# Projections and transposes of an attention kernel in 64-row tiles, and PSUM as four equal places

**Trace summary.** How to read it: one execution, slowest core, us unless ns; L and a number is a source line. 1 busy time by engine, 2 the same in 40 slices (tenths; PEclk the granted TensorE clock), 3 DMA queues, 4 the chain that set the end, 5 groups by cost and what they waited for, 6 DMA issues and landing times. The chain is left out here.

```text
span 1084.1 us, 22071 instructions
## 1 busy us (share of the span) xinstructions
PE 1033.0 (95%) x7427; PEld 675.5 (62%) x7427; DVE 915.7 (84%) x1546; ACT 745.6 (69%) x1709; POOL 582.8 (54%) x918
## 2 busy tenths in 40 slices
PE   7899999999999999999999999999999999999895
PEld 5566666666666666666666666666666666666563
DVE  5988888988888888888889888888988888898967
ACT  5667667666676666676676667667666766766777
POOL 5355655555565455556555556655555565554364
PEclk9999999999999999999999999999999999999998
DMA  5255565445556545555654455565445556554542
GB/s 163 57 126 130 129 146 125 117 107 129 133 125 147 119 110 119 127 127 133 147 126 113 108 128 127 133 148 124 114 111 126 132 127 147 122 123 113 118 113 78
DMA packets 74209, 134.07 MB, mean 124 GB/s; under 512 B 26864, under 2 KB 36848, under 8 KB 74096
## 3 DMA queue, kind: packets, MB, share of 16 engines
q1 hardware_dynamic: 73520, 132.26, 51.6%
q10 hardware_dynamic: 576, 0.39, 0.2%
HBM read 21.17 MB, written 2.36 MB: 22 GB/s over the span
## 5 line engine op out<-in xcount | busy, mean ns | idle before, releaser
L746 DVE TENSOR_SCALAR_CACHE_REDUCE tile<-ps_s 128x1024 f32<-128x1024 f32 x512 | 608.5, 1222 | 137.7 <-PE ps_s L984 132.2
L576 ACT ACTIVATE tile<-tile,neg_max 128x640 f32<-128x640 f32 (+7 forms) x512 | 396.2, 774 | 206.7 <-POOL tile L407 206.4
L984 PE MATMUL ps_s<-ks,qs 64*128 64x512 f32 x3072 | 425.9, 409 | 6.0 <-DVE tile L746 4.0
L407 POOL TENSOR_SCALAR_AFFINE_SELECT tile<-tile 128x128 f32<-128x128 f32 x512 | 149.6, 293 | 449.3 <-DVE tile L746 446.9
L984 PEld LDWEIGHTS ps_s<-ks,qs 64*128 64x128 f32 x3072 | 269.7, 185 | 125.9 <-issue 61.7
L1038 PE MATMUL ps_x<-pt,vs 128*64 128x256 f32 (+1 forms) x2560 | 270.2, 361 | 1.1 <-issue 1.1
L755 DVE STREAM_TRANSPOSE stage<-tile 128x640 f32<-128x640 f32 (+3 forms) x256 | 255.2, 1025 | 0.0
L1038 PEld LDWEIGHTS ps_x<-pt,vs 128*64 128x64 f32 x2560 | 175.0, 137 | 107.9 <-issue 35.8
L997 PE MATMUL ps_x<-ident,tile 128*128 128x128 f32 x640 | 117.3, 290 | 22.6 <-ACT pt L624 11.9
L997 PEld LDWEIGHTS ps_x<-ident,tile 128*128 128x128 f32 x640 | 69.1, 140 | 103.2 <-issue 51.8
L918 PE MATMUL ps_x<-xs,ws 128*128 128x512 f32 x381 | 119.0, 421 | 0.1
(11 more groups left out here) (92 smaller groups left out, 576.7 us busy)
## 6 DMA issues: line engine op xcount, KB each, us to landing
pt<-stage SPq DMA_DIRECT2D x512, 120.0 KB, 2.5
pt<-stage SPq DMA_DIRECT2D x512, 88.0 KB, 2.1
rb<-recips SPq DMA_DIRECT2D x64, 256.0 KB, 4.1
y<-in_L_attn_x SPq DMA_DIRECT2D x3, 512.0 KB, 8.2
out<-y SPq DMA_DIRECT2D x3, 512.0 KB, 3.2
pt<-in_L_attn_Wkv SPq DMA_DIRECT2D x2, 384.0 KB, 6.7
pt<-in_L_attn_x SPq DMA_DIRECT2D x2, 256.0 KB, 4.6
wos<-in_L_attn_Wo SPq DMA_DIRECT2D x1, 512.0 KB, 7.2
```

Source lines behind the costliest of these rows:

```text
L407: pool.affine_select(out=block_of, in_=block_of, compare_op=ALU.is_ge, fill=fill, base=0, pattern=[[-1, P]], channel_multiplier=1).then_in ...
L576: act.activation(cols, cols, ACT.Exp, bias=neg_max[:, at:at + 1], scale=-1.0, accum_out=sums[:, p % 2, a, t:t + 1]).then_inc(s_exp, 1)
L746: dve.tensor_scalar(tile[:, at, :], ps_s[scores_at(p, t, a)][:, :], -SCALE, None, ALU.mult, ALU.min, accum_out=neg_max[:, at:at + 1]).then ...
L984: ins = mm(ps_s[scores_at(p, t, a)][:, c * HALF:(c + 1) * HALF], qs[rows, p % 2, qh, t * P:(t + 1) * P], ks[rows, p % 2, kh, c * HALF:(c + ...
```

**Starting point.**

| | before |
|---|---|
| time, median of 3 runs | 1086.66 us |
| span of the profiled execution | 1084.1 us |
| TensorE matmul busy (PE) | 1033.0 us, 95%, 7427 instructions |
| TensorE weight loads busy (PEld) | 675.5 us, 62% |
| VectorE busy (DVE) | 915.7 us, 84%, 1546 instructions |
| ScalarE busy (ACT) | 745.6 us, 69%, 1709 instructions |
| GpSimd busy (POOL) | 582.8 us, 54% |
| clock granted to TensorE | 9 tenths or more in all but the last of 40 slices |

**Reference program.**

```python
q = (x @ Wq).reshape(B, N, H, Dh).transpose(0, 2, 1, 3)
kv = x @ Wkv                                  # k and v alike
s = jnp.einsum('bhid,bhjd->bhij', q * scale, k)
gm = jnp.max(s, axis=-1, keepdims=True)       # over all keys, the masked ones too
p = jnp.where(causal_mask, 0.0, jnp.exp(s - gm))
out = jnp.einsum('bhij,bhjd->bhid', p, v) / (jnp.sum(p, axis=-1, keepdims=True) + EPS)
y = out.transpose(0, 2, 1, 3).reshape(B, N, H * Dh) @ Wo + bo
x = layernorm(x + y)                          # then the feed-forward part and layernorm again
```

**Patch.** All TensorE work except P*V is issued as pairs of 64-row tiles. A projection of q or k (128 rows deep, 2 halves of 512 columns, 3 terms, so 6 matmuls) becomes 12 matmuls in two passes: in the first, rows 0 to 63 add to one bank and rows 64 to 127 to the other; in the second they change places. v and the output projection are split alike. A 128x128 transpose becomes two, of 64 rows each, whose moving tile is a 64x64 identity, into two banks.

PSUM becomes four two-bank places that scores and all side work share, by the tables ORDER and FOLLOWS. So ScalarE takes q, k, v and the output each in one instruction of 1024 columns and the turned steps in three groups (0 and 1, 2, 3). `ot` is doubled, `full_k` holds 1024 columns, and every engine has a new written-out order.

```diff
-TURNED_IN = {0: ((0, 1),), 1: ((0, 1),), 2: ((0,), (1,)), 3: ((0,), (1,))}
+GROUPS = ((0, 1), (2,), (3,))
+NPLACES = 4
+FOLLOWS = {
+    ("scores", 0, 0,): (("scores", 6, 0,), 1),
+    ("scores", 0, 1,): (("scores", 7, 0,), 1),
+    ("scores", 1, 0,): (("pv", 2,), 2),
+    ("scores", 1, 1,): (("scores", 7, 1,), 1),
+    ("scores", 2, 0,): (("q",), -1),
+    ("scores", 2, 1,): (("scores", 1, 1,), 0),
+    ("scores", 3, 0,): (("out",), 2),
+    ("scores", 3, 1,): (("v",), 0),
+    ("scores", 4, 0,): (("group", 0,), 0),
+    ("scores", 4, 1,): (("scores", 3, 0,), 0),
+    ("scores", 5, 0,): (("group", 1,), 0),
+    ("scores", 5, 1,): (("scores", 4, 0,), 0),
+    ("scores", 6, 0,): (("group", 2,), 0),
+    ("scores", 6, 1,): (("scores", 4, 1,), 0),
+    ("scores", 7, 0,): (("pv", 0,), 0),
+    ("scores", 7, 1,): (("scores", 6, 1,), 0),
+    ("q",): (("scores", 0, 0,), 1),
+    ("k",): (("scores", 2, 1,), 1),
+    ("v",): (("scores", 1, 0,), 0),
+    ("out",): (("scores", 0, 1,), -2),
+    ("group", 0,): (("scores", 2, 0,), 0),
+    ("group", 1,): (("scores", 3, 1,), 0),
+    ("group", 2,): (("k",), -1),
+    ("pv", 0,): (("scores", 5, 0,), 0),
+    ("pv", 1,): (("scores", 5, 1,), -1),
+    ("pv", 2,): (("pv", 1,), 0),
+}
...
-        ot = sb("ot", [P, N])
+        ot = sb("ot", [P, 2, N])
-        full2 = sb("full2", [P, HALF])
+        full_k = sb("full_k", [P, N])
-        ps_s = [psum(f"ps_s{n}", [P, N]) for n in range(NSCORES)]
-        ps_x = [psum(f"ps_x{n}", [P, HALF]) for n in range(NSHARED)]
+        places = [psum(f"ps{n}", [P, N]) for n in range(NPLACES)]
...
+            low, high = slice(0, DH), slice(DH, P)
+            across = (((low, 0), (high, 1)), ((high, 0), (low, 1)))
+
+            def turn_group(p, g):
+                place = place_for(("group", p, g))
+                drained(("group", p, g))
+                pe.wait_ge(s_exp, SLOTS * p + 2 * GROUPS[g][-1] + 2)
+                n = 0
+                for a in range(2):
+                    for t in GROUPS[g]:
+                        for j in range(t + 1):
+                            for h, rows in enumerate((low, high)):
+                                out_cols = place[:, h * HALF:(h + 1) * HALF].rearrange("p (q c) -> p q c", q=2)
+                                ins = turn(out_cols[:, :, n * 32:n * 32 + 32],
+                                           tile[rows, slot_of(p, t, a), j * P:(j + 1) * P], ident[rows, rows])
+                            n += 1
+                ins.then_inc(s_group, 1)
+
+            def project_qk(p, what, n):
...
+                for m, (wh, xh) in enumerate(terms):
+                    for rows, c in across[n]:
+                        cols = slice(c * HALF, (c + 1) * HALF)
+                        ins = mm(place[:, cols], ws[rows, "qk".index(what), wh, r * P:(r + 1) * P],
+                                 xs[rows, b % XSLOTS, xh, cols], start=(n == 0 and m == 0), stop=(n == 1 and m == 2))
+                ins.then_inc(s_side[what] if n == 0 else s_proj[what], 1)
...
+            def project_out(p, n):
...
+                for rows, c in across[n]:
+                    ins = mm(place[:, c * HALF:(c + 1) * HALF], wos[rows, p % PAIRS, :],
+                             ot[rows, p % 2, c * HALF:(c + 1) * HALF], start=(n == 0), stop=(n == 1))
+                ins.then_inc(s_side["out"] if n == 0 else s_out, 1)
...
+            for k in range(ALL_PAIRS):
+                scores(k, 0, 0)
+                scores(k, 0, 1)
+                scores(k, 1, 0)
+                scores(k, 1, 1)
+                if k < LAST:
+                    project_qk(k + 1, "q", 0)
...
+                if k < LAST:
+                    project_qk(k + 1, "q", 1)
...
+                if k >= 2:
+                    project_out(k - 2, 0)
+                project_values(k, 0)
+                if k >= 2:
+                    project_out(k - 2, 1)
+                project_values(k, 1)
+                scores(k, 2, 0)
+                scores(k, 2, 1)
+                scores(k, 3, 0)
+                scores(k, 3, 1)
+                turn_group(k, 0)
+                if k < LAST:
+                    project_qk(k + 1, "k", 0)
...
+                if k < LAST:
+                    project_qk(k + 1, "k", 1)
...
+                scores(k, 4, 0)
+                scores(k, 4, 1)
+                turn_group(k, 1)
+                turn_group(k, 2)
+                scores(k, 5, 0)
+                scores(k, 5, 1)
+                scores(k, 6, 0)
+                scores(k, 6, 1)
+                values(k, 0, (0, 1))
+                if k >= 1:
+                    values(k - 1, 1, (2,))
+                scores(k, 7, 0)
+                scores(k, 7, 1)
+                if k >= 1:
+                    values(k - 1, 2, (3,))
```

More of the change, by code:

```diff
@@ L24 @@
 MASKED = 3.0e38
+GATE_SLOTS = (0, 1) if RING == 8 else (2, 3)
+GATE_FREE = 2 if RING == 8 else 4
+MOMENTS_SLOT = 2 if RING == 8 else 4
+MOMENTS_FREE = 3 if RING == 8 else 5
 UNITS = TILES // 2
@@ L58, in x_half, with x_with @@
     b, r = p // PAIRS + 1, p % PAIRS
-    return [(b, r - 1)] if b < B and r in (1, 2) else []
+    return (b, r - 1) if 0 <= p < ALL_PAIRS and b < B and r in (1, 2) else None
+X_WITH = (1, 1)
+def x_with(p):
+    return x_half(p + X_WITH[1])
 def slot_of(p, t, a):
@@ L68, in v_place @@
     return i % 2 * 4 + j if j < 4 else 4 + j
[L71 to L104, removed]
@@ L107 @@
[L107 to L112, removed]
+NPLACES = 4
+ORDER = [
+    ("scores", 0, 0, 0),
+    ("scores", 0, 1, 0),
+    ("scores", 1, 0, 0),
+    ("scores", 1, 1, 0),
+    ("q", -1),
+    ("out", 2),
+    ("v", 0),
+    ("scores", 2, 0, 0),
+    ("scores", 2, 1, 0),
+    ("scores", 3, 0, 0),
+    ("scores", 3, 1, 0),
+    ("group", 0, 0),
+    ("k", -1),
+    ("scores", 4, 0, 0),
+    ("scores", 4, 1, 0),
+    ("group", 1, 0),
+    ("group", 2, 0),
+    ("scores", 5, 0, 0),
+    ("scores", 5, 1, 0),
+    ("scores", 6, 0, 0),
+    ("scores", 6, 1, 0),
+    ("pv", 0, 0),
+    ("pv", 1, 1),
+    ("scores", 7, 0, 0),
+    ("scores", 7, 1, 0),
+    ("pv", 2, 1),
+]
@@ new lines, in is_real, with places_of_users @@
+def is_real(user):
+    kind, p = user[0:2]
+    return 1 <= p <= ALL_PAIRS if kind in ("q", "k") else 0 <= p < ALL_PAIRS
+def places_of_users():
+    place, before, users = {}, {}, []
+    fresh = 0
+    for k in range(-4, ALL_PAIRS):
+        for kind, *rest, back in ORDER:
+            user = (kind, k - back, *rest)
+            (kind2, *rest2), ago = FOLLOWS[(kind, *rest)]
+            past = (kind2, user[1] - ago, *rest2)
+            if past in place:
+                place[user] = place[past]
+                before[user] = past if is_real(past) else before.get(past)
+            else:
+                place[user] = fresh
+                fresh += 1
+            users.append(user)
+    assert fresh == NPLACES
+    first = [place["scores", 0, 0, 0], place["scores", 0, 0, 1]]
+    names = first + [n for n in range(NPLACES) if n not in first]
+    return {user: names.index(n) for user, n in place.items() if is_real(user)}, before, [u for u in users if is_real(u)]
@@ L115, in at_least @@
+PLACE, BEFORE, USERS = places_of_users()
+LAST_IN = {PLACE[user]: user for user in USERS}
+K_IN, TOKENS_IN, SHARED, GATE_IN = sorted(LAST_IN, key=lambda n: -USERS.index(LAST_IN[n]))
+LATE = [("out", LAST, 0), ("pv", LAST, 1), ("pv", LAST, 2), ("out", LAST, 1), ("sum", 3, 0), ("sum", 3, 1)]
+LATE_BANK = {user: n % 2 for n, user in enumerate(LATE)}
+LATE_BEFORE = {user: LATE[n - 2] for n, user in enumerate(LATE) if n >= 2}
 def at_least(eng, sem, value):
@@ L334, in spread_recips, with move @@
                                  ).then_inc(s_rb, 16)
[L336 to L348, removed]
+            def move(p, u, part):
+                if part == 0:
+                    if p == 0 and u == 2:
+                        sp.wait_ge(f_wt, 1)
+                    if p == 0 and u == 3:
+                        sp.wait_ge(s_wlo, 3)
+                        sp.wait_ge(s_w0lo, 3)
+                    at_least(sp, s_pv[u - 1], p)
+                    sp.wait_ge(s_turned, 8 * p + 4 * (u - 2) + 4)
+                a = part
+                for b in range(4):
@@ L432, in square @@
                 pool.tensor_tensor(part, part, part, ALU.mult).then_inc(f_act, 1)
[L434 to L447, removed]
+            for k in range(ALL_PAIRS):
+                if k > 0:
+                    split(k, 3)
+                if k >= 1:
+                    mask(k - 1, 6, 1)
+                if k >= 1:
+                    mask(k - 1, 7, 0)
+                if k >= 1:
+                    mask(k - 1, 7, 1)
+                if k >= 2:
+                    norm(k - 2, 1)
+                mask(k, 0, 0)
+                mask(k, 0, 1)
+                mask(k, 1, 0)
+                if k < LAST:
+                    split(k + 1, 0)
+                mask(k, 1, 1)
+                if k < LAST:
+                    split(k + 1, 1)
+                mask(k, 2, 0)
```

(150 more changed lines are left out.)

469 lines of the change are left out of this document (224 added, 245 removed).

**Predicted.** TensorE was taken to bound the loop. Per pair, 1.2 to 1.8 us from transposes plus 1 to 2 from height changes minus 1 to 2 for shared places gave about 1.5, or 48 us: 1040 us predicted, range 995 to 1098.

**Effect.** The kernel now needs 4.6% less time.

The changed kernel takes 1036.45 us (median of 4 runs, 1035.79 to 1037.54) against 1086.54 us for the kernel before in the same comparison: a ratio of 0.9539, 95% interval 0.9526 to 0.9553, or 50 us less.

A forecast was written before the change was run, and what follows sets the result against it.

The forecast's parts named there:

- TensorE sets the pace, and shortening its chain shortens the loop: Loop over pairs, 31.5 us each: less TensorE work shortens it until VectorE, with 26.3 us per pair, takes over.
- Half transposes save 1.2 to 1.8 us per pair: TensorE's 20 transposes per pair: half tiles side by side with half the moving columns should halve their time, saving 1.2 to 1.8 us.
- A change between tile heights costs 0.1 to 0.2 us, and about ten of 16 go: TensorE's switches between 128-row and 64-row work: about 10 of 16 per pair go, saving 1 to 2 us.
- The projections keep their time: Projections on TensorE in 64-row tiles: they keep their columns and hence their time, so no gain or loss.
- Shared places give back 1 to 2 us per pair: Scores sharing four PSUM places with everything else: waits for ScalarE's late copies cost 1 to 2 us per pair.
- The sum, 1.5 us per pair: Whole loop: transposes plus height changes minus waits for places, about 1.5 us per pair, times 32, or 48 us.

**Why the prediction was right in its sum, and wrong in most of its terms.**

**Main cause of the outcome.** With every transpose and projection put back into 128-row form, on the new places and orders, the kernel took 1039.1 us against 1086.2 us before. The new places, joined side work and orders carry 47 of the 50 us. TensorE, which is 98% busy in the middle before, does the same 7427 matmuls there in 15 runs of like work per pair of heads in place of 24, with 10 changes of tile height in place of 16, and its period, the time per pair of heads, falls from 31.64 to 30.03 us. Of these 1.61 us, 0.34 is idle time (0.71 to 0.37 us) and 1.27 is shorter work, or 0.21 us for each of six changes if they are all of it. They are not shown to be: between the two kernels the changes and the number of runs fell together. With the runs kept at 15 and only the tiles next to one step of scores varied, that step took 1.38 us without a change of height, 1.47 and 1.50 with one and 1.59 with two, so the change alone costs 0.09 to 0.12 us there. The Trainium skill states a reason, in TensorEngine Tiling (Array Packing), section Key Properties: changing the tiling mode drains TensorE. These four times agree with it. Splitting three runs of scores with side work, which added six changes and five runs, cost 0.10 us for an interruption by start times alone, and at most 0.21 us per change. If each of the six costs what one did beside that step, they are 0.5 to 0.7 of the 1.27 us (an estimate); what makes up the rest, such as the fewer and longer runs themselves, stays open.

**TensorE sets the pace, and shortening its chain shortens the loop: right.** VectorE went from 86% to 90% busy and did not become the limit.

**Half transposes save 1.2 to 1.8 us per pair: wrong, the largest miss.** With full transposes put back alone the kernel took 1046.6 us, 10.2 more than the changed kernel, or 0.3 us per pair. In 540 us of the middle the busy time of transposes is 17.4 us less with the halves (32.7 against 50.1), but 13.6 us of that were waited away: idle time in front of them, for the last exponential, is 5.8 us more, and in front of q and k 7.8 us more. From start to next start, waits included, the halves are only 0.07 us per pair shorter; the other 0.25 us are in the scores, next to which four changes of height went. Also, what was read as the price of transposes before, 3.7 us per pair of busy time, was in good part the price of standing in five short runs: the same 20 full transposes in two runs were busy for 2.8 us. Issuing the halves one after the other instead of side by side cost 1 us in all. The Trainium skill, in TensorE: Matmul & The Clock Gate, section The mechanism, states that a weight load overlaps running matmuls only in another row group. Busy transposes of 32.7 us side by side against 43.3 us one after the other agree with it, while from start to next start both took 2.7 us per pair.

**A change between tile heights costs 0.1 to 0.2 us, and about ten of 16 go: right in size.** The price was confirmed, and 12 changes went. But 6 of the 12 are taken out by the order alone, without a 64-row tile.

**The projections keep their time: wrong.** A projection in 64-row tiles adds its two halves of depth in two passes, and the second waits for the first. q and k take 3.66 us per pair so against 3.08 us in full matmuls, although four fewer changes of height come with it. With the projections alone put back the kernel took 1028.8 us, 7.6 less than the changed kernel. This part of the change is a loss, and the same with full transposes: 1039.1 against 1046.6 us. The four kernels add up: halved transposes are worth 10 us, halved projections cost 7.5 us.

**Shared places give back 1 to 2 us per pair: the waits came, but far smaller.** All idle time of TensorE was 0.71 us per pair before and 1.14 after, so 0.43 more; with the 128-row forms it was 0.37, less than before. In the changed kernel 12.3 us in 540, or 0.7 per pair, stand in front of q and k, 9.0 of them ended by VectorE: k takes over a place of scores that VectorE has to empty first, which is the kind of wait that was feared. The order was fitted to the places. How much hangs on the fit was seen by undoing it: with single steps of scores between the side work the same places took 1268.6 us, in part at a lower granted clock (0.97 in place of 1.00).

The sum, 1.5 us per pair, met the measured 50 us, 1.57 for each of 32 pairs, by luck, because the terms' errors cancelled: about 1.2 us too much for the transposes (1.5 against 0.3) and 0.24 us for the projections' loss (7.6 us over 32 pairs), which was not seen, against a gain of 1.47 us from places, joined work and orders, for which the prediction had 1.5 from fewer changes less 1.5 for waits, nothing. What stays open is how the 47 us divide between places and order. ScalarE's joined evictions are worth 3.5 us of them (in pieces again: 1042.6 us). The old order was not run on four places, nor the new order on the old ones; two steps of scores in a row fill four places of scores, and before there were three.

**What to carry to other kernels.**

Where TensorE is over 95% busy, count its runs of like work and changes of tile height per loop and add up start to start, before pricing single instructions: the same matmuls took 1.61 us of 31.64 less in 15 runs than in 24. Compare loops over whole periods, as a stretch that cuts one off shifts the mean. Cut a full-depth matmul into row halves only if nothing has to wait between its passes; halves are for work whose results don't add up, such as transposes. Move one engine's order only together with the turns of the buffers: three pieces of side work moved by half a step of scores cost 1.9 us of waits per pair.

**What the runs showed that I had not expected.**

- A matmul of 128 rows and 512 columns of split float32 takes as long from start to start as a pair of 64-row ones side by side: 6 full ones 1.58 us (528.62 to 530.20 in the run with projections put back, between 64-row neighbours), 6 pairs of scores 1.59 us between 128-row ones.
- The wait of a second pass for the first shows up as 0.25 to 0.35 us between starts (k 1.83 and q 1.84 us, against 1.58 and 1.49 in full matmuls), though all of it stays on TensorE.
- The same 12 matmuls of scores took 1.38 us between 64-row neighbours and 1.59 between 128-row ones.
- Moving three pieces of side work by half a step of scores slowed the kernel from 1039.1 to 1140.3 us.
